# Attention queries of two batches computed together as split products of 256 columns

## The edit

For batches 4 to 13 the queries of an even batch and the odd one after it come from one product stream: `pair_unit` makes two blocks of 128 query features for both batches in one PSUM bank, with the moving operand reaching from the odd batch's latents (`QIN`) to the even batch's (`KVH`, `KVL`), 128 columns each. `Wq` is split into `WQS` by GpSimd during batches 2 and 3. The queries of odd batches lie in `Q_ODD`. Two units run in half 1 of the odd batch before, two in half 0 of the even batch. The inputs of every second batch are turned, loaded and modulated earlier, and the values of half 1 of even batches go to banks 7 and 4. The order of work on all five engines is rewritten to fit.

```diff
--- before.py
+++ after.py
@@ -129,6 +129,7 @@
 
     views = {"WKV_XT": [view(XT_SIZE, KD) for _ in range(2)], "WS13": [view(WS13_SIZE, KD) for _ in range(2)],
              "WS2": [view(FT * D, FT) for _ in range(2)]}
+    queries = at[0]
     at[0] += APART
     mid = at[0]
     views["MID"] = [view(MID_SIZE, FT) for _ in range(2)]
@@ -138,7 +139,19 @@
     at[0] = mid
     views["KQ"] = [(view(NP * KEYS, NP), view(NP * P, NP)) for _ in range(2)]
     assert end == BIG_SIZE
+    at[0] = 2 * XT_SIZE
+    views["Q_ODD"] = [view(NP * P, NP) for _ in range(2)]
+    views["QIN"] = [view(KD * P, KD) for _ in range(2)]
+    views["WQS"] = [big[:, at[0] + i * KD * INNER:at[0] + (i + 1) * KD * INNER]
+                    .rearrange("p (h k f) -> p h k f", h=2, k=KD) for i in range(2)]
+    assert at[0] + 2 * KD * INNER <= queries
     return views
+def side_by_side(low, high):
+    assert low.ap == high.ap and low.offset < high.offset
+    return bass.AP(low.tensor, low.offset, [low.ap[0], [high.offset - low.offset, 2]] + [list(d) for d in low.ap[1:]])
 
 
 def attention_part(nc, a, mem):
@@ -195,6 +208,7 @@
 
 
         (KH, QH), (KL, QL) = mem["KQ"]
+        Q_EVEN, Q_ODD, QIN, WQS = (QH, QL), mem["Q_ODD"], mem["QIN"], mem["WQS"]
         VALUES = [[sb(f"V0_{i}", [128, 2, INNER // 2]) for i in range(2)], [sb("V1", [128, 2, INNER // 2])]]
 
 
@@ -216,6 +230,9 @@
         PROJ = [4, 5, 6]
         OB = 7
         PV_BANK = [OB, PROJ[0]]
+        U_BANK = [OB, PROJ[0], PROJ[0], PROJ[0]]
+        V_APART = [OB, PROJ[0]]
 
         FIRST_ROWS = 2
 
...
@@ -322,6 +343,20 @@
         def values(H, par):
 
             return VALUES[H][par if H == 0 else 0]
+        def queries_of(b, par):
+            paired = not isinstance(b, int) or 3 <= b < NB - 2
+            return Q_ODD if paired and par else Q_EVEN
+        def both_queries(m, u):
+            part = slice(2 * u, 2 * u + 2)
+            return side_by_side(*(q[m][:, part, :].rearrange("p j q -> p (j q)") for q in (Q_ODD, Q_EVEN)))
+        def both_sums(u):
+            return PS[:, U_BANK[u], :].rearrange("p (b w) -> p b w", b=2)
 
         def early(h, n):
 
@@ -433,13 +468,37 @@
                     rows = mem["xs"][P * t:P * (t + 1), :] if isinstance(t, int) else mem["xs"][bass.ds(t * P, P), :]
                     sp.dma_start(rows, ZERO).then_inc(d_zero, 16)
 
+            def even_half_0(n):
+                if isinstance(n, int):
+                    load_rows(n + 2)
+                load_rows(n + 3)
+                store_inputs(n + 2)
+                move_probs(n, 0)
+            def half_1(n, rows=False, inputs=False):
+                if rows:
+                    load_rows(n + 3)
+                load_residual(n - 1)
+                store_sum(n - 2)
+                if inputs:
+                    sp.wait_ge(d_int, 16 * 4 * (n + 1))
+                    store_inputs(n + 3)
+                move_probs(n, 1)
+                clear_rows(n)
             batch(0, first=True)
             sp.wait_ge(p_const, 4)
             batch(1, second=True)
             clear_rows(1)
-            with sp.Fori(2, NB - 2) as n:
-                batch(n)
-                clear_rows(n)
+            even_half_0(2)
+            half_1(2, inputs=True)
+            move_probs(3, 0)
+            with sp.Fori(0, LOOPS - 1) as i:
+                half_1(2 * i + 3, rows=True)
+                even_half_0(2 * i + 4)
+                half_1(2 * i + 4, inputs=True)
+                move_probs(2 * i + 5, 0)
+            half_1(NB - 3)
             sp.wait_ge(p_wsl, FT)
             load_w13(1)
             batch(NB - 2, rows=False)
@@ -495,9 +554,37 @@
                     for j in kept(b, H, i):
                         pool.dma_start(PT[H][QUADS[j], i, :, :, :], PR[H][QUADS[i], j, :, :, :]).then_inc(d_own[H], 16)
 
-            def batch(b, par, following=True, norm=True, between=None):
+            def queries_weights(i):
+                H, k = divmod(i, KD)
+                pool.wait_ge(d_wq[H], 16)
+                pool.tensor_copy(WQS[0][:, H, k, :], WQ[:, H, k, :]).then_inc(p_wqh, 1)
+                pool.wait_ge(p_wqh, i + 1)
+                pool.tensor_tensor(WQS[1][:, H, k, :], WQ[:, H, k, :], WQS[0][:, H, k, :].bitcast(FP32),
+                                   ALU.subtract).then_inc(p_wql, 1)
+            def half_0(b, par):
                 keep_probs(b - 1, 1)
-                if following:
+                kv_lo(b + 1, 1 - par)
+                if par == 1:
+                    load_inputs(pool, b + 2)
+                rstd(3, 1, v_mv3, p_ve3, p_rs3, b - 1)
+            def odd_half_1(b, n):
+                keep_probs(b, 0)
+                pool.wait_ge(a_qin, n)
+                pool.tensor_tensor(QIN[1][:, :, :], KVF[1][:, :, P:KEYS], QIN[0][:, :, :].bitcast(FP32),
+                                   ALU.subtract).then_inc(p_qin, 1)
+                norms(b + 3)
...
+            def batch(b, par, following=True, loaded=False, norm=True, between=None):
+                keep_probs(b - 1, 1)
+                if following and not loaded:
                     load_inputs(pool, b + 1)
                 ahead = HP if between else 0
                 for j in range(ahead):
@@ -567,18 +654,34 @@
             for k in range(4, KC):
                 wo_split(k)
             batch(1, 1)
-            batch(2, 0)
+            queries_weights(0)
+            keep_probs(1, 1)
+            load_inputs(pool, 3)
+            norms(4)
+            kv_lo(3, 1)
+            rstd(3, 1, v_mv3, p_ve3, p_rs3, 1)
+            queries_weights(1)
+            keep_probs(2, 0)
+            load_inputs(pool, 4)
+            queries_weights(2)
+            norms(5)
+            half_0(3, 1)
+            queries_weights(3)
             with pool.Fori(0, LOOPS - 1) as i:
-                batch(2 * i + 3, 1)
-                batch(2 * i + 4, 0)
+                odd_half_1(2 * i + 3, i + 1)
+                half_0(2 * i + 4, 0)
+                even_half_1(2 * i + 4)
+                half_0(2 * i + 5, 1)
+            keep_probs(NB - 3, 0)
 
...
@@ -619,20 +722,32 @@
                 act.wait_ge(t_q, h + 1)
                 if not early(h, 2):
                     act.wait_ge(t_lg, 2 * (h - 1))
-                act.activation(QH[:, HP * H:HP * (H + 1), :], quads(PROJ[0]), ACT.Copy, scale=QSCALE).then_inc(a_q, 1)
+                q = queries_of(h // 2, h // 2 % 2)[0]
+                act.activation(q[:, HP * H:HP * (H + 1), :], quads(PROJ[0]), ACT.Copy, scale=QSCALE).then_inc(a_q, 1)
+            def pair_hi(e, u):
+                act.wait_ge(t_q, 2 * e + u + 1)
+                act.wait_ge(t_lg, 2 * (2 * e - 1 + u // 2))
+                act.activation(both_queries(0, u), both_sums(u), ACT.Copy, scale=QSCALE).then_inc(a_q, 1)
+            def next_hi(n):
+                act.wait_ge(v_kvf, n + 1)
+                act.activation(QIN[0][:, :, :], KVF[1][:, :, P:KEYS], ACT.Copy).then_inc(a_qin, 1)
 
             def k_hi(h, H, i):
                 act.wait_ge(t_k, 2 * h + i + 1)
                 lo = HP * H + 2 * i
                 act.activation(KH[:, lo:lo + 2, :], twos(PROJ[1 + i]), ACT.Copy).then_inc(a_k, 1)
 
-            def v_all(h, H, par, tile):
+            def v_all(h, H, par, tile, banks=PROJ[1:3]):
                 act.wait_ge(t_v, 2 * h + tile + 1)
                 if H == 0 and not early(h, 4):
                     act.wait_ge(t_pv, h - 3)
                 if H == 1 and not early(h, 2):
                     act.wait_ge(t_pv, h - 1)
-                act.activation(values(H, par)[:, tile, :], PS[:, PROJ[1 + tile], :], ACT.Copy).then_inc(a_v, 1)
+                act.activation(values(H, par)[:, tile, :], PS[:, banks[tile], :], ACT.Copy).then_inc(a_v, 1)
 
             def exps(h, b, H, p, final=False):
                 g = p // 2
@@ -691,6 +806,46 @@
                         kv_hi(b + 1, 1 - par)
                 for tile in range(2):
                     v_all(h, 0, par, tile)
+            def paired_half_0(b, par):
+                h = 2 * b
+                exps(h, b, 0, 0)
+                if par == 0:
+                    pair_hi(b, 2)
+                k_hi(h + 1, 1, 0)
+                exps(h, b, 0, 1)
+                k_hi(h + 1, 1, 1)
+                exps(h, b, 0, 2)
+                if par == 0:
+                    pair_hi(b, 3)
+                exps(h, b, 0, 3)
+                for p in range(HP):
+                    normalise(h, 0, p)
+                    if p == 1:
+                        kv_hi(b + 1, 1 - par)
+                for tile in range(2):
+                    v_all(h, 0, par, tile)
+            def paired_half_1(b, par):
+                h = 2 * b + 1
+                exps(h, b, 1, 0)
+                o_hi(h - 3, b - 1, 0)
+                exps(h, b, 1, 1)
+                o_hi(h - 2, b - 1, 1)
+                if par == 1:
+                    next_hi(b + 2)
+                k_hi(h + 1, 0, 0)
+                exps(h, b, 1, 2)
+                k_hi(h + 1, 0, 1)
```

(214 more changed lines are left out.)

## The computation

```python
x = layer_norm(ctx_1024, ln1_w, ln1_b)
lat = layer_norm(_layernorm(x_in), ln2_w, ln2_b)
lat = lat * (1.0 + scale[:, None, :]) + shift[:, None, :]
q = jnp.einsum('bld,ed->ble', lat, Wq)
kv_in = jnp.concatenate((x, lat), axis=-2)
kv = jnp.einsum('bld,ed->ble', kv_in, Wkv)
k, v = jnp.split(kv, 2, axis=-1)
logits = jnp.einsum('bhqd,bhkd->bhqk', q * attn_scale, k * attn_scale)
w = jax.nn.softmax(logits, axis=-1)
out = jnp.einsum('bhqk,bhkd->bhqd', w, v)
x_in = x_in + jnp.einsum('ble,de->bld', out, Wo)
x_in = x_in + expert_layer(_layernorm(x_in))
```

## The kernel as it stood

| | |
|---|---|
| median of 3 runs | 681.52 us (679.93 to 681.71) |
| the profiled execution's own time | 684.3 us |
| its span | 682.6 us |
| mean granted TensorE clock | 0.997 |
| TensorE matmuls busy | 669.3 us, 98% of the span |
| weight loads busy | 621.9 us, 91% |
| VectorE busy | 471.7 us, 69% |
| ScalarE busy | 432.4 us, 63% |
| GpSimd busy | 270.4 us, 40% |

### Its profile

How to read it: one execution, slowest core, us unless ns; L and a number is a source line. 1 busy time by engine, 2 the same in 40 slices (tenths; PEclk the granted TensorE clock), 3 DMA queues, 4 the chain that set the end, 5 groups by cost and what they waited for, 6 DMA issues and landing times. The chain is left out here.

```text
span 682.6 us, 17829 instructions
## 1 busy us (share of the span) xinstructions
PE 669.3 (98%) x5891; PEld 621.9 (91%) x5892; DVE 471.7 (69%) x972; ACT 432.4 (63%) x1170; POOL 270.4 (40%) x428
## 2 busy tenths in 40 slices
PE   8889999999999999999999999999999999999997
PEld 7779999899899999998999988898899999999997
DVE  5887878877877877787788657466645786444443
ACT  3897888888878788788888874532434554222222
POOL 1753334243242342433465641047420454424333
PEclk9989999999999999999999999999999999999999
DMA  7544455555455455455446432103667999888870
GB/s 278 167 139 111 139 148 140 125 142 156 118 143 153 120 146 146 124 141 150 135 124 172 124 94 94 54 1 95 184 210 238 322 341 286 256 265 259 259 243 5
DMA packets 77934, 111.74 MB, mean 164 GB/s; under 512 B 28732, under 2 KB 45758, under 8 KB 77632
## 3 DMA queue, kind: packets, MB, share of 16 engines
q1 hardware_dynamic: 66016, 92.73, 45.5%
q0 software_dynamic: 8864, 18.38, 9.5%
q10 hardware_dynamic: 3008, 0.03, 0.3%
HBM read 63.74 MB, written 16.67 MB: 118 GB/s over the span
## 5 line engine op out<-in xcount | busy, mean ns | idle before, releaser
L1034 PE MATMUL PS<-BIG 128*128 128x256 f32 (+1 forms) x1164 | 195.9, 322 | 4.3 <-DVE BIG L825 2.1
L1034 PEld LDWEIGHTS PS<-BIG 128*128 128x128 f32 x1164 | 163.6, 189 | 21.9 <-issue 5.1
L653 ACT ACTIVATE PR<-PS,NMX 128x256 f32<-128x256 f32 x256 | 119.1, 484 | 41.3 <-DVE NMX L838 41.2
L2125 PE MATMUL PS<-XST,W 128*128 128x128 f32 x1012 | 116.7, 275 | 0.0
L496 POOL DMA_DIRECT2D PT<-PR x128 | 65.2, 515 | 127.1 <-DVE PR L850 80.6
L2125 PEld LDWEIGHTS PS<-XST,W 128*128 128x128 f32 x1012 | 115.0, 192 | 0.1
L662 ACT ACTIVATE PR<-PR,RINV 128x256 f32<-128x256 f32 x256 | 106.1, 520 | 0.0
L850 DVE STREAM_TRANSPOSE PR<-PR 128x512 f32<-128x512 f32 x124 | 81.9, 688 | 4.3 <-ACT PR L662 1.2
L838 DVE TENSOR_REDUCE NMX<-PS 128x4 f32<-128x1024 f32 x64 | 75.5, 1198 | 0.1
L1594 POOL DMA_INDIRECT out_x<-YS,WHO x23 | 31.6, 1375 | 84.9 <-DVE YS L1975 74.1
L1052 PE MATMUL PS<-KVF,WQ 128*128 128x128 f32 x512 | 63.8, 278 | 0.0
(11 more groups left out here) (191 smaller groups left out, 1101.9 us busy)
## 6 DMA issues: line engine op xcount, KB each, us to landing
PT<-PR SPq DMA_DIRECT2D x368, 64.0 KB, 2.3
W<-in_w SPq DMA_DIRECT2D x29, 640.0 KB, 4.4
W<-in_w SPq DMA_DIRECT2D x21, 768.0 KB
PT<-PR POOLq DMA_DIRECT2D x128, 64.0 KB, 2.5
turned<-CXN SPq DMA_DIRECT2D x15, 256.0 KB, 2.0
INT<-turned POOLq DMA_DIRECT2D x56, 64.0 KB, 2.8
xs_sorted<-C SPq DMA_DIRECT2D x26, 128.5 KB, 3.0
W<-in_w SPq DMA_DIRECT2D x8, 352.0 KB, 3.9
```

Source lines behind the costliest of these rows:

```text
L653: last = act.activation(probs, logits, ACT.Exp, bias=NMX[:, g, own, p % 2:p % 2 + 1], accum_out=SUM[:, p, own:own + 1])
L1034: last = pe.matmul(dst, stat(s, k), mov(m, k), start=n == 0, stop=n == len(todo) - 1)
L2125: last = pe.matmul(h[:, P * c:P * (c + 1)], lhs13(W13[par], k, c), XST[par][:, :, k, :], start=k == 0, stop=k == KD - 1)
```

## Expected

TensorE was taken as the limit, busy for all of each 40 us slice from 120 to 240 us. From 681.5, 6.6 us saved over five pairs gives 674.9; 1.0 us of stall makes 675.9 us, range 673.5 to 681.0.

## Timing with the edit

Slower: a run takes 6.8% more time than it did.

The changed kernel takes 727.31 us (median of 4 runs, 727.12 to 728.03) against 681.18 us before: the ratio is 1.0682, 95% interval 1.0663 to 1.0700. It is 46 us slower where 5.6 us less was forecast. The profiled span is 725.3 us.

What follows compares the result with a forecast made beforehand.

Steps and rivals of the forecast that it cites:

- TensorE is the limit, and time taken from it counts: In the loop, TensorE is always busy at full clock; removing matmul time shortens the loop equally if its feed arrives in time.
- Two single-precision units a batch, 7.02 us a pair, become 48 split products of 5.70 us; 1.32 us saved a pair: Query products on TensorE, batches 4 to 13: 7.02 us a pair becomes 5.70, saving 1.32, or 6.6 over five pairs.
- The other work of ScalarE and VectorE is the same in size: In the loop, the remaining work of ScalarE and VectorE keeps its size; no time was added for it.
- The latents arrive about when TensorE asks, 0.2 us of stall a pair: Odd batch, before the first pair unit: latents arrive some 8 us into the second half; stall 0.2 us a pair, 1.0 in all.
- The strongest slower case: Latents' chain 2 us late a pair, ScalarE blocked delaying exponentials: 10 us against 6.6 saved, 685 us; slower given 0.12.
- The weight split on GpSimd lies beside TensorE: The weight split on GpSimd runs alongside TensorE's work; no time was added for it.

## Afterwards

### Why the prediction was wrong

The prediction said 675.9 us; the kernel took 727.31 us. The main cause is one that it left out: in the changed order SyncE asks for the next rows only after it has issued twelve moves of probabilities, which takes 7.5 us, while VectorE needs those rows for a step that stands ahead of its clearing of the bank of the second pair unit (one of the four new product groups of a pair of batches). With only these requests put ahead of the moves, the kernel took 691.53 us, 35.8 of the 46 us less; and with them put behind the moves in the kernel before the change, that one took 797.21 us in place of 681.09.

- **TensorE is the limit, and time taken from it counts.** True of the kernel before, busy for all of each 40 us slice from 120 to 240 us. The condition that the prediction set, that what feeds TensorE still arrives in time, did not hold: the new order made TensorE wait, 24.5 us over the five turns for VectorE's low half of an attention output and 7.2 us for GpSimd's low half of the latents.
- **Two single-precision units a batch, 7.02 us a pair, become 48 split products of 5.70 us; 1.32 us saved a pair.** Right. With the rows asked for ahead of the moves and the turned inputs ahead of GpSimd's subtraction, a turn without a stop took 48.06 us against 49.40 before, 1.34 us less. The Trainium skill, "FP8 and Floating Point Precision", section "TensorE Precision Notes", says that true FP32 takes 4 passes through the array. The trace agrees: the eight products of a unit (the profile lists 16 records for them) take 1.70 us, 212 ns each, near to four times 128 columns at 2.4 GHz (213 ns).
- **"The other work of ScalarE and VectorE is the same in size."** This is the step that failed. As to size it was right: over the five turns VectorE was busy for 198.8 us before and 200.9 after, ScalarE for 206.6 and 206.4. But the sum took from it that this work costs nothing, and gave no term to its order. VectorE's statistics of new rows stood between the two low halves of half 1 before the change too. In the odd batch the diff gives them the rows of batch b+3 in place of b+2, and puts the request for these rows behind the twelve moves of half 0, where it had stood ahead of them. Both edits were in the diff, and the twelve issues of 0.63 us in SyncE's timeline before. VectorE then waited 28.9 us for the rows in five turns, up to 6.1 us each.
- **The latents arrive about when TensorE asks, 0.2 us of stall a pair.** Mis-sized. With the rows asked for ahead of the moves TensorE stopped 11.0 us in five turns, 2.2 us a pair. When GpSimd also asked for the turned inputs ahead of a 1.3 us subtraction, 691.53 us came down to 680.44, 11.1 us less.
- **The strongest slower case, the latents 2 us late a pair and 685 us.** The right size of that delay, but not all of what it costs: with the rows in time, the 36 products behind the stop took 7.3 to 7.4 us in three of the five turns and 5.9 in the other two, 4.4 us more in all, and the 2 us lost ahead of the loop come on top, so that kernel took 691.53 us. Nor was it the main cause. With GpSimd's order changed and nothing else the kernel took 729.25 us in one run, no less than 727.31: VectorE waited 7.9 us less for the inputs and 7.9 us more for the rows.
- **The weight split on GpSimd lies beside TensorE, and no word on the way into the loop.** The first use of the new order, in batch 2, has VectorE wait 6.9 us for rows too, and TensorE 4.8 us behind it. From batch 1 to batch 3 the changed kernel takes 57.70 us against 49.51. With the rows asked for first 51.2 us are left, and 51.46 with both orders changed. In the trace of that last kernel TensorE stops twice there, 0.81 and 0.94 us, and ahead of the second VectorE waits 2.57 us for GpSimd, which had first issued inputs (2.20 us) and split a block of `Wq` (1.95 us). So the split does not lie wholly beside TensorE; this is read from the trace and was not tested by a run.
- **No word on the clock after a stop.** In the second turn of the loop, the second pair unit and the values took 6.72 us at a granted clock of 0.62 where 4.36 us would do (1.43 us, half of the 24 key products' 2.85, plus 2.93 for the twelve value products): 2.4 us more on top of the 4.67 us stop. In the five turns the same 24 products took 5.77, 6.72, 7.23, 6.90 and 5.74 us, 10.6 us more than five times 4.36. A clock of 0.62 is a mix of its two levels, 1.2 and 2.4 GHz. The Trainium skill, "TensorE: Matmul & The Clock Gate", Part 1, "What's actually happening", says that throttled is the default state and activity releases it, and the trace agrees: the clock fell after TensorE had stood for most of 6 us (busy for 1.40 of 6.06), and was back at 1.00 in the half after.

Five turns took 284.83 us, 44.4 us more than 5 x 48.08 (49.40 less the 1.32 us forecast). TensorE's two waits make 31.7 us of these, and the slow products behind the stops 10.6 us; 2.1 us are left.

With both requests put earlier the change came to 680.44 us against 681.09, level to within 0.3%. In the loop it won 2.6 us and not 6.6, as the later turns lose 0.8 us of the 1.34 in the mean, most of it in five stops of 0.5 to 0.8 us in odd batches; the way into the loop cost 2.0 us. The five stops end at four different waits, and what would remove them is left open.

### What to carry to other kernels

When a change gives a consumer other data or a new place, look for the request that feeds it on the queue engine and for what stands ahead of it there: here twelve short issues were a wall of 7.5 us. Then read an in-order engine's program as a chain: a wait anywhere in it delays all behind it, here a statistics step that nobody was in a hurry for, ahead of a subtraction that freed a bank. And where two waits follow each other on one engine, mend the one that ends last first: mending the earlier one alone gave nothing here (729.25 us), and behind the other it gave 11.1 us.

### What the runs showed of the hardware

Twelve issues in a row outlasted a transfer here: twelve moves of 64 KB took SyncE 7.5 us to issue, 0.63 us each, while one landed 2.3 us after its issue in the median. The Trainium skill, "DMA: Bandwidth & Descriptors", section "Issuing engines are not separate DMA queues", says of the time that a sequencer takes to initiate a DMA that it "is usually small relative to the DMA itself". This kernel's trace differs: 0.63 us is over a quarter of 2.3 us, and twelve in a row are three times as long.

Stops of nearly the same length did not cost the same. With only the rows asked for earlier, two stops of 2.20 and 2.00 us in the same place of the loop were followed by the same 36 products in 7.34 us at a clock of 0.77 and in 5.87 us at 1.00. The length did not decide it: of the five such stops the longest, 2.45 us, was followed by 5.90 us, and one of 2.05 us by 7.38.
